# First two gate products taken by halves of the tokens, each half in its own PSUM bank

**Profiler page.** How to read it: one execution, slowest core, us unless ns; L and a number is a source line. 1 busy time by engine, 2 the same in 40 slices (tenths; PEclk the granted TensorE clock), 3 DMA queues, 4 the chain that set the end, 5 groups by cost and what they waited for, 6 DMA issues and landing times.

```text
span 286.9 us, 5651 instructions
## 1 busy us (share of the span) xinstructions
PE 279.4 (97%) x1825; PEld 249.2 (87%) x1825; DVE 202.7 (71%) x467; ACT 170.9 (60%) x365; POOL 145.8 (51%) x138
## 2 busy tenths in 40 slices
PE   6999999999999999999999899999999999999995
PEld 5888988888988898898998789989989999888895
DVE  3899899989988978836558686555446545446973
ACT  3797967999759555536675545437477545432331
POOL 5498020433750135864877777666786776620000
PEclk9999999999999999999999999999999999999999
DMA  6999990017995011444244444344344534449922
GB/s 210 344 377 383 386 409 0 0 11 113 243 267 115 0 40 39 76 68 64 56 77 70 75 64 73 62 69 61 61 78 77 84 62 56 55 84 358 331 75 73
DMA packets 32584, 36.92 MB, mean 129 GB/s; under 512 B 4390, under 2 KB 29740, under 8 KB 32524
## 3 DMA queue, kind: packets, MB, share of 16 engines
q0 software_dynamic: 9616, 13.01, 28.2%
q1 hardware_dynamic: 20672, 21.31, 22.4%
q10 hardware_dynamic: 2268, 2.23, 2.2%
HBM read 24.68 MB, written 13.96 MB: 135 GB/s over the span
## 4 chain that ended last, share of the span: by engine, by line
PE 90%; DVE 5%; POOL 2%; issue 2%; ACT 1%; POOLq 0%; ACTq 0%; DVEq 0%
PE ps L396 75%; PE ps L656 6%; PE ps L479 5%; PE ps L400 1%; PE ps L492 1%; PE ps L413 1%; DVE hT_lo L1087 1%; POOL rn L1504 1%; DVE Wpj_lo L1247 1%; DVE stats L1059 0%; DVE X L1080 0%; DVE dec L1118 0%; POOL Waiv_raw L1541 0%; PE ps L507 0%; DVE xgT_lo L1322 0%
## 5 line engine op out<-in xcount | busy, mean ns | idle before, releaser
L1552 POOL DMA_INDIRECT xg<-xh_dram,gather_u x39 | 46.6, 1195 | 47.4 <-DVE picks L1314 34.8
L1561 POOL DMA_INDIRECT acc_dram<-yb,gather_u x39 | 61.9, 1587 | 16.3 <-issue 9.4
L396 PE MATMUL ps<-h2T_lo,Wgu_hi 128*128 128x512 f32 (+1 forms) x132 | 42.9, 386 | 0.0
L396 PE MATMUL ps<-h2T_hi,Wgu_hi 128*128 128x512 f32 (+1 forms) x132 | 40.9, 391 | 0.0
L396 PE MATMUL ps<-h2T_hi,Wgu_lo 128*128 128x512 f32 (+1 forms) x132 | 40.1, 385 | 0.0
L396 PE MATMUL ps<-Wd_hi,guT_hi 128*128 128x256 f32 x128 | 36.3, 284 | 0.1
L1331 DVE TENSOR_TENSOR aT_lo<-ps,aT_hi 128x256 fp32r<-128x256 f32 x39 | 16.6, 425 | 27.9 <-ACT aT_hi L911 21.1
L396 PE MATMUL ps<-Wd_hi,guT_lo 128*128 128x256 f32 x128 | 36.1, 282 | 0.0
L396 PE MATMUL ps<-Wd_lo,guT_hi 128*128 128x256 f32 x128 | 36.1, 282 | 0.0
L1252 DVE TENSOR_TENSOR gu<-gu,ps 128x512 f32<-128x512 f32 x31 | 21.2, 684 | 14.0 <-PE ps L396 10.9
L869 ACT ACTIVATE gu<-ps 128x512 f32<-128x512 f32 x31 | 18.4, 595 | 20.2 <-PE ps L396 20.2
(11 more groups left out here) (190 smaller groups left out, 683.7 us busy)
## 6 DMA issues: line engine op xcount, KB each, us to landing
sums<-acc_dram SPq DMA_DIRECT2D x8, 512.0 KB, 7.8
acc_dram<-zero SPq DMA_DIRECT2D x1, 2176.0 KB, 14.8
Wgu_raw<-in_L_attn_w_gate_up_dram SPq DMA_DIRECT2D x4, 512.0 KB, 9.3
Wfc_raw<-in_L_ffn_w_fc_dram SPq DMA_DIRECT2D x4, 512.0 KB, 13.7
xh_dram<-X ACTq DMA_DIRECT2D x4, 512.0 KB, 7.9
Wpj_raw<-in_L_ffn_w_proj_dram SPq DMA_DIRECT2D x4, 512.0 KB, 9.8
X<-in_L_attn_x_dram SPq DMA_DIRECT2D x3, 512.0 KB, 6.3
out_dram<-X SPq DMA_DIRECT2D x3, 512.0 KB, 4.8
```

The costliest lines, as they stand in the source:

```text
L396: return nc.tensor.matmul(dst, lhs, rhs, start=start, stop=stop, skip_group_check=group)
L1552: pool.indirect_dma_start(out=xg[i % XG][:, :], out_offset=None, in_=xh_dram, in_offset=bass.IndirectOffsetOnAxis(ap=gather_u[:, i:i + 1], ...
L1561: pool.indirect_dma_start(out=acc_dram[i % 2], in_=yb[i % YB][:, :], in_offset=None, compute_op=ALU.add, out_offset=bass.IndirectOffsetOnA ...
```

**Starting point.**

- median of 3 runs: 288.6 us (288.12 to 288.84)
- span of the profiled execution: 286.9 us
- TensorE busy: 279.4 us, 97% of the span
- VectorE busy: 202.7 us, 71%
- ScalarE busy: 170.9 us, 60%
- GpSimd busy: 145.8 us, 51%
- share of TensorE in the chain that ended last: 90%

**Task.**

```
xn = layernorm(x)
h = rmsnorm(xn, pre_norm_w)
a = sigmoid(h @ w_a + decay_bias); i_gate = sigmoid(h @ w_i); v = h @ w_v
rec_out = chunked_scan(a, sqrt(clip(1 - a * a, 1e-08)) * (i_gate * v))
y = xn + rec_out @ out_proj_w
gate, up = split(rmsnorm(y, ffn_norm_w) @ w_gate_up)
attn = y + silu(gate) * up @ w_down
ffn = sum over the top 2 of 8 experts: prob_e * (relu(xn @ w_fc[e]) ** 2) @ w_proj[e]
out = x + attn + ffn
```

**Modification.** The first transposes (batch 0 only) go to a bank for each half of the tokens instead of each half of the channels: bank TX + 0 takes tiles 0 and 1, bank TX + 1 takes tiles 2 and 3. ScalarE and VectorE split each bank in one instruction over both channel halves. The pieces n = 0 and n = 1 are computed together in `first_gates`, 12 matmuls of 256 columns for each half of the tokens. On ScalarE the conversion of the second half of w_a goes ahead of the second `normalise_first`, on VectorE that of the first half does.

```diff
@@ transpose_x
-                        last = nc.tensor.transpose(ps[:, TX + k, j * P:(j + 1) * P], X[c][:, j, k * P:(k + 1) * P],
+                        bank, at = (TX + k, j) if c else (TX + j // 2, 2 * k + j % 2)
+                        last = nc.tensor.transpose(ps[:, bank, at * P:(at + 1) * P], X[c][:, j, k * P:(k + 1) * P],
                                                    ident[:, :])
+                    if (c, j) == (0, 1):
+                        last.then_inc(xT_half, 1)
@@ aiv: the branch for (b, n) == (0, 0) is taken out; instead, on TensorE
+            def first_gates():
+                for side in range(2):
+                    cols = slice(side * S // 2, (side + 1) * S // 2)
+                    for m, (l, h) in enumerate(((0, 0), (1, 0), (0, 1))):
+                        if m == 0:
+                            pe.wait_ge(*((hT_hi_half, 1) if side == 0 else (hT_hi, K)))
+                        if m == 2:
+                            pe.wait_ge(*((hT_lo_half, 1) if side == 0 else (hT_split, K)))
+                        for k in range(K):
+                            if side == 0 and m == 0:
+                                pe.wait_ge(*((w_half, 1) if k == 0 else (w_hi, 1)))
+                            if side == 0 and m == 1:
+                                pe.wait_ge(w_first_lo, k + 1)
+                            for n in range(2):
+                                last = product(ps[:, rec_bank(0, n), cols], Waiv[l][:, k, n * P:(n + 1) * P],
+                                               hT[0][h][:, k, cols], side + m + k == 0, m == 2 and k == K - 1, True)
+                                if (side, m, k) == (1, 2, K - 1):
+                                    last.then_inc(aiv_done, 1)
@@ TensorE's list
             keep_clock(12, 7)
-            aiv(0, 0)
-            aiv(0, 1)
+            first_gates()
@@ ScalarE
+            def split_first(h):
+                act.wait_ge(*((xT_half, 1) if h == 0 else (xT_done, 1)))
+                cols = slice(h * S // 2, (h + 1) * S // 2)
+                ins = A.activation(hT[0][0][:, :, cols], ps[:, TX + h, :].rearrange("p (k n) -> p k n", k=K), ACT.Copy)
+                ins.then_inc(*((hT_hi_half, 1) if h == 0 else (hT_hi, K)))
@@ ScalarE's list
             gates_hi_first(0)
+            gates_hi_first(1)
             normalise_first(1)
-            gates_hi_first(1)
-            split_h(0)
+            split_first(0)
+            split_first(1)
@@ VectorE
+            def split_first(h):
+                dve.wait_ge(*((hT_hi_half, 1) if h == 0 else (hT_hi, K)))
+                cols = slice(h * S // 2, (h + 1) * S // 2)
+                ins = V.tensor_tensor(hT[0][1][:, :, cols], ps[:, TX + h, :].rearrange("p (k n) -> p k n", k=K), hT[0][0][:, :, cols].bitcast(F32),
+                                      ALU.subtract)
+                ins.then_inc(*((hT_lo_half, 1) if h == 0 else (hT_split, K)))
@@ VectorE's list
             normalise_first(0)
+            gates_lo_first(0)
             normalise_first(1)
-            gates_lo_first(0)
             gates_lo_first(1)
-            split_h(0)
+            split_first(0)
+            split_first(1)
```

More of the change, by code:

```diff
@@ L218, in recurrent_moe_block @@
         xh_stored = [sem(f"xh_stored{b}") for b in range(B)]
+        xT_half, hT_hi_half, hT_lo_half = sem("xT_half"), sem("hT_hi_half"), sem("hT_lo_half")
         xT_done, hT_hi, hT_split, wr_hi, wr_split = sem("xT_done"), sem("hT_hi"), sem("hT_split"), sem("wr_hi"), sem("wr_split")
@@ L440, in aiv @@
                 col = what * D + r * P
[L441 to L453, removed]
+                for m, (l, h) in enumerate(PRODUCTS if b == 0 else ((0, 0), (1, 0), (0, 1))):
                     if b == 0 and m == 0 and r == 0:
```

**Forecast.** TensorE was taken to bound the kernel where the change acts. An earlier start (0.05 to 0.15 us), shorter products (0.07 us) and a closed 0.2 us wait summed to 0.1 to 0.4 us; 0.3 us off 288.6 gave 288.3 us, range 287.7 to 288.9.

**Effect.** The kernel needs nearly the same time, 0.18% less.

The changed kernel takes 288.07 us (median of 17 runs, 287.90 to 288.23), against 288.63 us (288.08 to 289.37, 17 runs) for the kernel before on the same chips. The ratio is 0.9982 with a 95% interval of 0.9975 to 0.9989: 0.56 us by the medians, 0.3 to 0.7 us by the interval.

The account below looks back on a forecast made before the run.

Parts of the forecast that it names:

- The first product starts at 9.25 us: First gate product on TensorE: hardly before 9.25 us, a gain of 0.15 us, counted as 0.05 to 0.15 us.
- 24 products of 256 columns take 2.88 us: First gate products on TensorE: 24 at 0.12 us each take 2.88 us against 2.95 us, about 0.07 us less.
- What moves TensorE's mark at 12.34 us: Start of the second gate pair: only moving this mark, or closing TensorE's one 0.2 us wait, can reach the end.
- The 0.12 to 0.22 us that I added up for TensorE: First gate products: 0.05 to 0.15 us from the earlier start plus about 0.07 us from the halved products.
- up to 0.2 us of the wait: TensorE's only other wait in the first 60 us, 0.2 us, which earlier statistics and normalisation may close.
- The wait of 0.2 us in front of the third batch's transposes closes: VectorE's split ends some 0.4 us earlier, so the next batch's statistics and normalisation may close TensorE's 0.2 us wait.
- The second normalisation comes 0.1 us later: ScalarE: the second weight conversion now stands ahead of the second normalisation, from 7.31 us, holding it back about 0.1 us.
- The first sigmoid comes about 1 us later: Both gate products finish together, so the first sigmoid comes about 1 us later; the bank it frees is not needed soon.

Follow-up runs that it names:

- changed, as a control: The changed kernel itself, unedited, run again beside the kernel before on the same chip: 288.14 us against 288.42 us, ratio 0.9988 (0.9979 to 0.9997).

**Why the prediction came out right in its number and wrong in its route.**

The change gained 0.56 us by the first measurement (288.63 to 288.07 us) and 0.28 us in a second one (288.42 to 288.14 us); forecast were 0.3 us and 288.3 us, with 288.07 us inside the range.

**The main cause.** The gain is made in the first 21 us, on ScalarE and GpSimd. ScalarE splits the first batch into a rounded part; with both token halves in banks of their own, it does one half before the last transposes are finished and has only 0.6 us of work behind them, not 1.09 us. It therefore turns to the conversion of the next gate's weights w_i at 9.32 us instead of 9.62 us, and GpSimd, which waits for it with its own part of that conversion, starts at 10.30 us instead of 10.62 us. From there GpSimd works almost without a gap on two conversions and the roots of two batches, with VectorE's small operations between them held behind its own; then VectorE normalises the third batch and splits the second, and the third batch's transposes on TensorE come 10.15 us later in both kernels: 20.45 us instead of 20.77 us. Behind them TensorE is nearly always busy, so the 0.32 us last to the end.

One trace of each kernel would not be enough for this, as the first stage of one and the same kernel lies up to 0.37 us apart between executions. A distance inside each trace depends on that far less: here from the start of the first batch's second four transposes, which ScalarE's split waits for, to GpSimd's start on w_i. Times in us:

| kernel | second four transposes start | GpSimd starts on w_i | from one to the other | third batch's transposes |
|---|---|---|---|---|
| before | 8.01 | 10.62 | 2.61 | 20.77 |
| before, experts' sums added later | 7.61 | 10.25 | 2.64 | 20.40 |
| before, new order of the weights' conversion alone | 7.78 | 10.43 | 2.65 | 20.58 |
| changed | 8.07 | 10.30 | 2.23 | 20.45 |
| changed, as a control | 8.07 | 10.29 | 2.22 | 20.45 |
| changed, six clock-keeping matmuls for twelve | 8.21 | 10.44 | 2.23 | 20.61 |
| changed, VectorE held behind its split | 7.78 | 10.00 | 2.22 | 20.16 |
| changed, sums added later (these transposes at a slower pace) | 8.07 | 10.55 | 2.48 | 20.70 |
| changed, ScalarE held by 0.19 us | 8.05 | 10.48 | 2.43 | 20.65 |
| changed, old order of the weights' conversion | 7.79 | 10.17 | 2.37 | 20.33 |

With the split by channels the distance is 2.61 to 2.65 us, with the split by halves of the tokens 2.22 to 2.37 us, unless the transposes are slow or ScalarE is held.

A copy put on ScalarE right before this conversion, which left TensorE's first products and VectorE's split where they were, moved GpSimd's start by 0.19 us and the transposes by 0.20 us, and took the time from 288.14 to 288.39 us, two medians whose intervals against the kernel before overlap slightly. In all ten traces, whatever had been edited, the distance from GpSimd's start to the third batch's transposes was 10.15 to 10.17 us.

**The first product starts at 9.25 us, because the clock-keeping matmuls run until then.** Right: 9.21 us. With six of them instead of twelve it started 0.34 us earlier, relative to the rest of that execution.

**24 products of 256 columns take 2.88 us, 0.07 us less than the twelve of before.** Wrong by a little: they took 2.96 us, the first four 0.56 us and not 0.48 us. Halving the products gained nothing by itself.

**What moves TensorE's mark at 12.34 us, the first product of the second gate pair, reaches the end.** This is the step that failed. The mark moved by 0.17 us, but TensorE's stream did not set the start of the third batch's transposes. With the first product 0.34 us earlier still, TensorE only waited 0.19 us in front of them, and the 10.17 us from GpSimd's start stood. Nor was the earlier mark needed: in the kernel before, the last product in front of them started at 20.22 us, and at the usual 0.23 us a product they could have come at 20.45 us. The 0.12 to 0.22 us that I added up for TensorE and up to 0.2 us of the wait were parts of one shift, not terms of one sum: the mark moved 0.17 us, the chain over ScalarE and GpSimd 0.32 us, and the wait shrank by about what lay between. With the route wrong, it is luck that the 0.3 us came close.

**The wait of 0.2 us in front of the third batch's transposes closes because VectorE's split of the first batch ends 0.4 us earlier.** The wait shrank by 0.17 us (TensorE still stood about 0.15 us beyond its pace), and the split ended 0.35 us earlier (10.57 to 10.22 us), but that was not why. With 0.20 us of extra work behind this split the transposes still came 10.16 us after GpSimd's start: VectorE's next operation of four columns does not end before GpSimd's conversion of w_i (0.02 to 0.03 us after it in all ten traces), and the extra work only shortens its stay there. The busy time could have hinted at it: GpSimd was at work for 10.82 of the 11.66 us between 12.34 and 24 us, nearly as full as TensorE there (11.49 us).

**The second normalisation comes 0.1 us later.** It came 0.29 us later (7.31 to 7.60 us), because GpSimd's small product in front of it took 0.47 us instead of 0.20 us. In this pair of traces it cost little, as in the one of before TensorE's last clock-keeping matmul in front of the transposes started only at 7.95 us: the transposes moved from 8.01 to 8.07 us. Where TensorE doubles its pace sooner it can cost more: with the halves alone, in the old order, they started at 7.79 us. The new order of the weights' conversion is no gain by itself: alone it made the kernel before 288.66 us against 288.36 us, and with the halves alone, in the old order, it was 288.03 us against 288.36 us.

**The first sigmoid comes about 1 us later and costs nothing.** Right: 11.34 to 12.25 us, and ScalarE stood idle for 0.62 us before its next normalisation all the same.

**What stays open.** Of the 0.56 us between the two profiled executions, 0.32 us lie in the start, and how much of it every execution gains is open: the distance inside the trace is shorter by 0.38 us, but the transposes in front of it started 0.06 us later, and in other executions the two moved otherwise. About 0.06 us lie in the expert stage. In the profiled execution of before, 0.17 us more went to a pause at 263.5 us, where the load of the experts' sums landed late and VectorE's split stood behind it. No other trace has a loss of this size behind 21 us: from the third batch's transposes to the first 256-column product of the last slice it was 256.84 us there and 256.47 to 256.62 us in the nine others. Whether such pauses explain why the kernel before spreads by 1.3 us and the changed one by 0.3 us in the first measurement is not shown; with these additions moved one slice later both kernels came out alike (288.23 and 288.30 us), and the changed one spread by 1.0 us. The unedited changed kernel spread by 0.7 us in its second measurement.

**What to carry to other kernels.**

When a change makes several engines free earlier, look for the one chain whose distance to the next common mark stays fixed, here 10.15 to 10.17 us in ten traces: the gain is that chain's. Compare start times on every engine with that mark before adding any of them up, and compare distances inside a trace, as single traces of one kernel can lie as far apart as the gain. A wait booked to one engine's last operation may have its root two engines upstream, on the engine that is without gaps in that stretch, here GpSimd with its conversions and roots. Here splitting an operand by tokens, not by channels, paid because it emptied the queue of the engine that feeds such a chain, and not by what the products gained.

**What the runs showed of the hardware that was not expected.**

**GpSimd and VectorE hold each other up.** GpSimd's product of two columns takes 0.20 us when it starts alone, and 0.46 to 0.48 us when it starts 0.06 to 0.08 us after VectorE's conversion of 256 columns. First the changed kernel:

```profile
7.03 0.48 DVE L1266 SCALAR_TENSOR_TENSOR Waiv_lo<-Waiv_raw,smalls,Waiv_hi 128x256 fp32r<-128x256 f32 x1 [0.56 <-ACT Waiv_hi L776]
```

```profile
7.10 0.47 POOL L1532 TENSOR_TENSOR nb<-rn,negm 128x2 f32<-128x2 f32 x1
```

Then the kernel with only the order changed, where GpSimd starts 0.03 us behind VectorE's start and the loss is VectorE's, 0.03 us:

```profile
6.90 0.51 DVE L1241 SCALAR_TENSOR_TENSOR Waiv_lo<-Waiv_raw,smalls,Waiv_hi 128x256 fp32r<-128x256 f32 x1 [0.59 <-ACT Waiv_hi L765]
```

```profile
6.93 0.20 POOL L1506 TENSOR_TENSOR nb<-rn,negm 128x2 f32<-128x2 f32 x1
```

In the other direction VectorE's operation of four columns took 0.96 us in the kernel with ScalarE held, until just after GpSimd's conversion had ended, against 0.17 us beside GpSimd's root of four columns:

```profile
11.97 0.96 DVE L1084 TENSOR_SCALAR tv<-mv 128x4 f32<-128x4 f32 x1
```

The Trainium skill, "GPSIMD Engine Reference", section "Specifications", says that GpSimd shares its SBUF interfaces with VectorE and contends with instructions that have two SBUF inputs; by the 0.47 us against 0.20 us the trace agrees, since this conversion reads two.

**TensorE doubles its pace at a different moment in each execution.** The first four transposes of the same instruction list took 1.11 us in the kernel before and 0.91 us in its copy with the sums added later; in the kernels derived from the changed one they took 0.66 us to 1.11 us. In the copy of the changed kernel with the sums added later even the second four, at 8.07 us, took 0.91 us instead of 0.66 us, and its first product came at 9.46 us instead of 9.21 us. The clock-keeping matmuls of 128 columns lie 0.11 us apart at the start (24 in 2.74 us), the pace of the level of 1.2 GHz, and 0.055 us apart by 9 us, that of 2.4 GHz, while the granted clock shown for the stretches from 2.8 to 9 us is 1.00 throughout. This and the start of the first normalisation, at 5.87 to 6.13 us, put the third batch's transposes at 20.77 us in the kernel before and at 20.40 us in its copy with the sums added later, as far apart as the effect looked for here. Only distances between two marks of one trace can be compared across kernels. The Trainium skill, "TensorE: Matmul & The Clock Gate", Part 1, says that the number of matmuls run at the lower rate varies from run to run of the same kernel; by these transposes the traces agree.
